# A graph layer and a mixture of experts on one core: the products H*S of groups 2 to 6 move from VectorE to GpSimd

## The chip, the cores and the metric

The kernel runs on 1 core of a Trainium2 chip. The metric is the device time of one execution in microseconds (us), lower is better. Names used below: TensorE is PE (its weight loads PEld), VectorE is DVE, ScalarE is ACT, GpSimd is POOL, SyncE is SP; "POOLq", "DVEq" are their sequencers. Source lines (L1141 and so on) are those of the kernel before; in the changed kernel VectorE's lines stand 9 further down.

## The reference

6250 nodes with 256 features each, 106250 directed edges (`src`, `dst`), 8 experts of which each node takes 2.

```
x = x + gnn(layernorm(x));  x = x + moe(layernorm(x))

gnn:  deg[i]  = edges with row i, at least 1
      H       = relu(X @ W_root + mean_of_neighbours(X) @ W_neigh + b)
      gg[i]   = sum over edges (i, c) of (H[i] - H[c])**2 / deg[i];   result tanh(gg)
moe:  probs = softmax(tokens @ router_w.T); the two largest, divided by their sum, are the shares
      out = tokens + sum over the two experts of share * (gelu(tokens @ w1[e] + b1[e]) @ w2[e] + b2[e])
```

## The kernel before

The nodes lie in 49 blocks of 128 rows (one row per partition), in `rows`, which holds for each block two fields of 256 floats and a column. Edges are sorted by node on the chip; two passes over 1856 entries each gather neighbour rows from DRAM by GpSimd's indirect DMAs into `ring` (16 slots), multiply them with a one-hot matrix on PE and add the result into `rows` on VectorE. These two passes fill the span to about 2283 us. The square of a difference is taken apart: with S the sum of neighbour rows H[c], Q that of their squares, and Hd a copy of H stored to DRAM (`h_rows`) and loaded back, the second pass leaves S in field 0 (the row's own part with its factor already in it) and Q in field 1, and gg needs Q - 2*H*S.

Behind the passes comes the part that the change touches, called the middle part here. It goes in 7 groups g of 7 blocks (1792 floats a partition), each step one instruction for the whole group or one for each block:

- `products_of(g)` (L1141, VectorE): field 0 times the reloaded H of the group (`hg`, three buffers: one in `hi_room`, two in `ring`), in place. `diffs(g)` (L1146): -2 times that plus field 1.
- ScalarE takes the tanh of the 7 blocks (`tanhs`, L749).
- `norm(g)` on VectorE: adds x (L1154, which counts `x1_ready` up), 7 statistics (L1157), 7 aggregations (L1161) and variance plus epsilon (L1165). ScalarE takes the square root of 7 numbers (`stds`, L753, for which it loads a function table first). `scale(g)` on VectorE: six small instructions from the reciprocal (L1172) to the shift (L1178), each waiting for the one before. ScalarE then writes the normed rows (`norms`, L758), PE transposes them (L1509), ScalarE copies the transposes (L767), PE makes the router's logits (L1519).
- `less_peak`, `shares` (L1188 to L1214), one and two groups behind, make softmax and the two picks. After groups 1, 4 and 6 the picks of a part (groups 0-1, 2-4, 5-6) are counted (`count_picks`), and `place_picks` (L1237 to L1250), standing after the scale of a later group, gives each pick its place in the expert buffers.

The order on VectorE is written out in a loop: norm(g), products_of(g+2), scale(g), place_picks and chunk_table if a part has been counted, diffs(g+2), less_peak(g-1), shares(g-2). Products and differences of groups 0 and 1 stand ahead of the loop. The first part's picks are placed at g = 4.

GpSimd's queue holds after the second gather pass only `send(0)`, `send(1)`, `send(2)` (L570: 28, 42 and 28 indirect DMAs that scatter normed rows to the expert buffers) and `fetch` (L581, the way back). send(0) waits for place_picks(0); the first expert chunk waits for all of send(0); send(1) waits for place_picks(1), which VectorE does after the first chunk's transposes. SP loads `hg` buffers again when `h_free` says that a product is done, and x when `x1_ready` says that an addition is done.

Of the kernel before, what the change touches and what calls it, by code (L numbers as in the profile page):

```python
# [7 lines left out]
D = 256  # L8
# [18 lines left out]
ENTRIES = LISTS * LIST_ENTRIES  # L27
# [28 lines left out]
TBLK = 7  # L56
TGRP = BLOCKS // TBLK
# [30 lines left out]
def gnn_moe(nc, x, src, dst, w_root, w_neigh, gnn_b, router_w, w1, b1, w2, b2, out):  # L88
# [6 lines left out]
    with ctx:  # L95
        def sb(name, shape, dt):
            return ctx.enter_context(nc.sbuf_tensor(name, shape, dt))
# [4 lines left out]
        def sem(name):  # L102
            return ctx.enter_context(nc.semaphore(name))
# [13 lines left out]
        rows = sb("rows", [P, BLOCKS, 2 * D + 1], f32)  # L117
# [69 lines left out]
        hg = (hflat[:, :].rearrange("p (j d) -> p j d", j=TBLK), hg1, hg2)  # L187
# [104 lines left out]
        rows_zero, oh_made, mult_done, added = sem("rows_zero"), sem("oh_made"), sem("mult_done"), sem("added")  # L292
# [9 lines left out]
        h_loaded = [sem(f"h_loaded{n}") for n in range(3)]  # L302
        x_loaded = [sem(f"x_loaded{n}") for n in range(2)]
        h_free, x1_ready, grp_done = sem("h_free"), sem("x1_ready"), sem("grp_done")
# [188 lines left out]
        def _(pool):  # L493
# [51 lines left out]
            for t in range(BLOCKS):  # L545
                normed(t)
                g, past = divmod(t - 2 * TBLK, TBLK)
# [14 lines left out]
            def send(j):  # L562
                first, blocks = TBLK * PART_FROM[j], PART_BLOCKS[j]
                pool.wait_ge(places_ready, j + 1)
                if j == 0:
                    pool.wait_ge(cleared, 16 * CLEARS)
                for r in range(TOP_K):
                    for b in range(blocks):
                        c = pick_column(first + b, r)
                        pool.indirect_dma_start(xc_dram[j], bass.IndirectOffsetOnAxis(ap=places[:, c:c + 1], axis=0),  # L570
                                                rows[:, first + b, D:2 * D], None).then_inc(sent[j], 16)

            def fetch(j):
# [3 lines left out]
                for g in range(PART_FROM[j], PART_FROM[j + 1]):  # L577
                    for t in range(g * TBLK, (g + 1) * TBLK):
                        for r in range(TOP_K):
# [2 lines left out]
                                                    bass.IndirectOffsetOnAxis(ap=places[:, c:c + 1], axis=0))\  # L582
                                .then_inc(y_last[t - first] if j == PARTS - 1 else y_in[g], 16)

            for j in range(PARTS):
                send(j)
            pool.wait_ge(sent[0], 16 * TOP_K * PART_BLOCKS[0])
# [226 lines left out]
        def _(dve):  # L814
# [290 lines left out]
            with dve.Fori(0, TGRP) as g:  # L1105
                for j in range(TBLK):
                    t = g * TBLK + j
                    own = rows[:, ds(t, 1), 0:D].rearrange("p a d -> p (a d)")
# [26 lines left out]
            def group_of(ap, g, lo):  # L1135
                return ap[:, g * TBLK:(g + 1) * TBLK, lo:lo + D]

            def products_of(g):
                dve.wait_ge(h_loaded[g % 3], 16 * (g // 3 + 1))
                own = group_of(rows, g, 0)  # L1140
                v.tensor_tensor(own, own, hg[g % 3], ALU.mult).then_inc(h_free, 1)  # L1141

            def diffs(g):
                dve.wait_ge(h_free, g + 1)
                own = group_of(rows, g, 0)
                v.scalar_tensor_tensor(own, own, -2.0, group_of(rows, g, D), ALU.mult, ALU.add).then_inc(u_ready, 1)  # L1146
# [3 lines left out]
            def norm(g):  # L1150
                dve.wait_ge(x_loaded[g % 2], 32 * (g // 2 + 1))
                dve.wait_ge(th_ready, TBLK * (g + 1))
                own = group_of(rows, g, 0)
                v.tensor_tensor(own, own, xg[g % 2], ALU.add).then_inc(x1_ready, 1)  # L1154
                dve.wait_ge(x1_ready, g + 1)
                for j in range(TBLK):
                    last = v.bn_stats(bn6[:, j, :], rows[:, g * TBLK + j, 0:D])  # L1157
                norm_link(last, g)
                v.sem_inc(tail_turn, 1)
                for j in range(TBLK):  # L1160
                    last = v.bn_aggr(mv[:, j, :], bn6[:, j, :])  # L1161
                norm_link(last, g)
                if g:
                    dve.wait_ge(sd_ready, g)
                v.tensor_scalar(col7(0), mv[:, :, 1], EPS, None, ALU.add).then_inc(var_ready, 1)  # L1165
# [3 lines left out]
            def scale(g):  # L1169
                cols = slice(g * TBLK, (g + 1) * TBLK)  # L1170
                dve.wait_ge(sd_ready, g + 1)
                scale_link(v.reciprocal(col7(2), col7(1)), g)  # L1172

                scale_link(v.tensor_tensor(col7(3), col7(2), col7(2), ALU.mult), g)
                scale_link(v.tensor_tensor(col7(3), col7(3), col7(0), ALU.mult), g)
                scale_link(v.tensor_scalar(col7(3), col7(3), -0.5, 1.5, ALU.mult, ALU.add), g)
                scale_link(v.tensor_tensor(rstd[:, cols], col7(2), col7(3), ALU.mult), g)
                v.scalar_tensor_tensor(nmr[:, cols], mv[:, :, 0], -1.0, rstd[:, cols], ALU.mult, ALU.mult).then_inc(coef_ready, 1)  # L1178
# [7 lines left out]
            def less_peak(g):  # L1186
                dve.wait_ge(lg_done, g + 1)
                peak_link(v.tensor_reduce(col7(6), logits, AX.X, ALU.max), g)  # L1188
                v.tensor_tensor(lg[:, 0, :, :], logits, wide(col7(6)), ALU.subtract).then_inc(lsub_ready, 1)
# [42 lines left out]
            def place_picks(j):  # L1232
                picks_before, picks_all = pick_sums(j)
                mask, scan = masks(j)
                columns = place_columns(j)
                dve.wait_ge(ptotals_done, j + 1)
                step(v.tensor_scalar(c8_i[:, :], picks_all, float(P - 1), None, ALU.add))  # L1237
                step(v.tensor_scalar(c8_i[:, :], c8_i[:, :], 7, None, ALU.arith_shift_right))
                step(v.tensor_copy(c8[:, 1, 0:N_EXP], c8_i[:, :]))
                step(v.memset(c8[:, 2, 0:1], 0.0))  # L1240
                step(v.tensor_tensor_scan(c8[:, 2, 1:N_EXP + 1], c8[:, 1, 0:N_EXP], c8[:, 1, 0:N_EXP], 0.0, ALU.add, ALU.max))
                step(v.scalar_tensor_tensor(c8[:, 3, 0:N_EXP], c8[:, 2, 0:N_EXP], float(P), picks_before,
                                            ALU.mult, ALU.add))
                for e in range(N_EXP):
                    last = v.tensor_tensor_scan(scan[:, e, :], mask[:, e, :], mask[:, e, :], c8[:, 3, e:e + 1],
                                                ALU.add, ALU.max)
                step(last)
                step(v.tensor_tensor(scan, scan, mask, ALU.mult))
                step(v.tensor_reduce(pick_pos[:, columns], scan.rearrange("p e c -> p c e"), AX.X, ALU.add))
                step(v.tensor_scalar(places[:, columns], pick_pos[:, columns], -1.0, None, ALU.add))  # L1250
                v.sem_inc(places_ready, 1)  # L1251

            def chunk_table(j):
                cap = PART_CAP[j]
                at_chunk = cmp_chunk.rearrange("p (m e) -> p m e", e=N_EXP)
                half = cap // 2
                for first, count in ((0, half), (half, cap - half)):
                    into = at_chunk[:, 0:count, :]
                    step(v.tensor_tensor(into, iota_row[0:1, first:first + count].unsqueeze(2).to_broadcast([1, count, N_EXP]),
                                         c8[0:1, 2, 0:N_EXP].unsqueeze(1).to_broadcast([1, count, N_EXP]), ALU.is_ge))  # L1260
                    step(v.tensor_reduce(exp_rowf[:, first:first + count], into, AX.X, ALU.add))
                step(v.tensor_scalar(exp_row[:, CAP_AT[j]:CAP_AT[j + 1]], exp_rowf[:, 0:cap], -1.0, float(N_EXP - 1),
                                     ALU.add, ALU.min))
                v.sem_inc(ct_ready, 1)
# [7 lines left out]
            counted = None  # L1272
            for g in range(TGRP):
                norm(g)
                if g + 2 < TGRP:
                    products_of(g + 2)
                scale(g)
                if counted is not None:
                    place_picks(counted)
                    chunk_table(counted)  # L1280
                    counted = None
                if g + 2 < TGRP:
                    diffs(g + 2)
                if g:
                    less_peak(g - 1)
                if g >= 2:
                    shares(g - 2)
                    counted = part_of_last.get(g - 2)
                    if counted is not None:
                        count_picks(counted)  # L1290
# [63 lines left out]
            for m in range(EXP_CHUNKS + 3):  # L1354
# [7 lines left out]
                g = blocks_done // TBLK  # L1362
# [250 lines left out]
```

## Time and profile before

| | us |
|---|---|
| median of 3 runs (lowest, highest) | 2705.53 (2703.8, 2707.12) |
| the profiled execution, its time | 2707.65 |
| the profiled execution, its span | 2704.6 |
| busy in the span: PE, DVE, ACT, POOL | 2105.2, 2098.3, 719.2, 1851.9 |
| mean granted clock of PE, as a share of full speed | 0.886 |

The span is what the trace shows from the first to the last instruction; 3.05 us lie around it. Busy time is an average over stages with different bounds. The middle part runs from 2283.8 us (the first product) to about 2404 us (the first expert chunk).

### The profile page before, as it was taken

The numbers are of one execution on the slowest core, as the hardware profiler recorded it, in microseconds if no ns is written. First come the engines' busy times: TensorE is split into PE (matmuls) and PEld (weight loads), VectorE is DVE, ScalarE is ACT, GpSimd is POOL, SyncE is SP. The second block draws the span as 40 slices with busy tenths as digits, with TensorE's granted clock in tenths as the row PEclk, the third lists the DMA queues.
The fourth block names the chain that finished last, engine by engine and source line by source line (L and its number), as shares of the span: only waits on it lengthen the run. The fifth ranks groups of instructions, "written<-read, shape, count | busy, mean of one in ns | idle before, by whom it ended". The sixth has DMA issues, their size and how long they took to land.

```text
span 2704.6 us, 42083 instructions
## 1 busy us (share of the span) xinstructions
PE 2105.2 (78%) x6300; PEld 1058.1 (39%) x6301; DVE 2098.3 (78%) x5514; ACT 719.2 (27%) x1950; POOL 1851.9 (68%) x1938
## 2 busy tenths in 40 slices
PE   1767767767777777766999999999999996679993
PEld 1633333333444444432222222222222222569992
DVE  8978887776677677668888888888888888876765
ACT  8611111000000000004333333333333333744440
POOL 1667777777777777766777777777777775067445
PEclk9967787877889898967999999999999999559996
DMA  4233333354444444335333333333333334347765
GB/s 117 92 93 102 103 101 101 105 144 127 133 145 145 145 145 145 105 102 161 105 105 105 105 105 104 105 104 105 105 105 105 105 105 146 109 136 236 216 195 171
DMA packets 189306, 337.36 MB, mean 125 GB/s; under 512 B 40165, under 2 KB 129447, under 8 KB 189223
## 3 DMA queue, kind: packets, MB, share of 16 engines
q0 software_dynamic: 89280, 243.91, 30.9%
q1 hardware_dynamic: 99943, 92.55, 10.7%
q8 instruction: 27, 0.44, 0.1%
q14 instruction: 56, 0.46, 0.1%
HBM read 273.02 MB, written 63.30 MB: 124 GB/s over the span
## 4 chain that ended last, share of the span: by engine, by line
POOL 39%; issue 18%; DMA 18%; PE 11%; DVE 3%; ACT 3%; ACTq 2%; POOLq 1%; DVEq 0%
POOL ring L523 33%; DMA ring<-h_rows,stage 9%; DMA ring<-xw_rows,stage 8%; PE ps L1442 7%; POOL expert_rows L570 4%; POOL rows L581 2%; PE ps L1553 2%; PE ps L1563 2%; ACTq L673 2%; ACT stage L667 1%; ACT ring L686 1%; PE ps L1541 0%; DVE rows L1109 0%; ACTq L667 0%; DVE rows L1141 0%
## 5 line engine op out<-in xcount | busy, mean ns | idle before, releaser
L1442 PE MATMUL ps<-ring,onehot 128*128 x3712 | 1669.8, 565 | 414.0 <-ACTq L688 240.0
L985 DVE TENSOR_TENSOR rows<-rows,ps 128x257 f32 (+1 forms) x1856 | 1030.0, 555 | 463.3 <-PE ps L1442 424.3
L1442 PEld LDWEIGHTS ps<-ring,onehot 128*128 128x128 f32 x3712 | 668.6, 211 | 1404.0 <-issue 1374.1
L523 POOL DMA_INDIRECT ring<-xw_rows,stage x832 | 800.7, 962 | 263.5 <-issue 228.3
L523 POOL DMA_INDIRECT ring<-h_rows,stage x832 | 791.1, 951 | 258.4 <-issue 227.6
L971 DVE TENSOR_SCALAR onehot<-iota_row,erow,nblk 128x128 f32<-128x128 f32 x1872 | 684.7, 366 | 2.4 <-issue 2.0
L686 ACT ACTIVATE ring<-ring 128x256 f32<-128x256 f32 x832 | 346.5, 417 | 653.6 <-DMA ring<-h_rows,stage 653.5
L667 ACT COPY stage<-idx_i 128x8 int32 (+1 forms) x208 | 40.8, 197 | 931.4 <-DMA ring<-xw_rows,stage 541.8
L570 POOL DMA_INDIRECT expert_rows<-rows,idx_i x98 | 100.5, 1026 | 123.5 <-DVEq L1251 94.3
L852 DVE TENSOR_TENSOR big<-big 128x256 f32<-128x256 f32 x448 | 177.0, 436 | 3.7
L581 POOL DMA_INDIRECT rows<-expert_results,idx_i x91 | 89.5, 983 | 95.4 <-DMA expert_results<-ring 55.2
L1553 PE MATMUL ps<-ring 128*128 128x128 f32 x952 | 129.9, 281 | 7.1 <-DVE ring L1314 3.9
L1563 PE MATMUL ps<-big,ring 128*128 x476 | 124.9, 386 | 0.1
L1553 PEld LDWEIGHTS ps<-ring 128*128 128x128 f32 x952 | 119.0, 196 | 8.9 <-DVE ring L1314 8.5
L801 ACT ACTIVATE ring<-ps,big 128x128 f32<-128x128 f32 x238 | 74.9, 365 | 149.0 <-PE ps L1553 148.0
L536 POOL TENSOR_SCALAR hi_room<-rows,rstd,nmr 128x256 f32<-128x256 f32 x49 | 39.5, 808 | 76.4 <-DVE nmr L1049 52.7
L1317 DVE COPY ring<-ps 128x256 f32<-128x256 f32 x119 | 50.3, 423 | 49.7 <-PE ps L1541 48.7
L1563 PEld LDWEIGHTS ps<-big,ring 128*128 128x128 f32 x476 | 82.9, 195 | 7.0 <-issue 0.4
L1314 DVE COPY ring<-big 128x512 f32 x119 | 52.3, 439 | 23.8 <-PE ps L1553 20.7
L1378 PE MATMUL ps<-ident,hi_room 128*128 128x128 f32 x98 | 19.6, 282 | 58.3 <-POOL hi_room L536 58.3
L1340 DVE SCALAR_TENSOR_TENSOR rows<-rows,share 128x256 f32<-128x256 f32 x91 | 43.9, 483 | 26.4 <-DMA rows<-expert_results,idx_i 24.9
L1509 PE MATMUL ps<-ident,rows 128*128 128x128 f32 x98 | 24.4, 428 | 47.6 <-ACT rows L758 44.2
(169 smaller groups left out, 1107.8 us busy)
## 6 DMA issues: line engine op xcount, KB each, us to landing
expert_rows<-zeros SPq DMA_DIRECT2D x17, 896.0 KB, 4.5
ring<-expert_rows SPq DMA_DIRECT2D x119, 128.0 KB, 2.6
expert_results<-ring SPq DMA_DIRECT2D x119, 128.0 KB
ring<-xw_rows,stage POOLq DMA_INDIRECT x832, 2.8
ring<-h_rows,stage POOLq DMA_INDIRECT x832, 2.7
xw_rows<-rows SPq DMA_DIRECT2D x7, 896.0 KB, 4.1
h_rows<-rows SPq DMA_DIRECT2D x7, 896.0 KB, 4.2
rows<-in_x SPq DMA_DIRECT2D x6, 896.0 KB, 11.1
```

What stands on the lines that cost most here:

```text
L523: pool.indirect_dma_start(ring[:, (slot + 1) % TURN, 0:D], None, table, bass.IndirectOffsetOnAxis(ap=stage[:, h, c:c + 1], axis=0))\
L570: pool.indirect_dma_start(xc_dram[j], bass.IndirectOffsetOnAxis(ap=places[:, c:c + 1], axis=0), rows[:, first + b, D:2 * D], None).then_in ...
L581: pool.indirect_dma_start(y_room(t, r), None, y_dram[j], bass.IndirectOffsetOnAxis(ap=places[:, c:c + 1], axis=0))\
L667: act.copy(stage[:, h, :], idx_i[:, ds(TURN * i + GROUP * h, GROUP)]).then_inc(staged, 1)
L686: act.activation(ring[:, room, D:2 * D], ring[:, room, 0:D], ACT.Square).then_inc(squared, 1)
L801: act.activation(hidT[:, par, f * P:(f + 1) * P], bank[2 + par][:, f * P:(f + 1) * P], ACT.Gelu, bias=b1_all[:, ds(e, 1), f]).then_inc(gel ...
L852: v.tensor_tensor(new[:, :, c, :], old[:, :, 0, :], old[:, :, 1, :], op).then_inc(sort_step, 1)
L971: v.tensor_scalar(onehot[:, slot // GROUP, slot % GROUP, :], iota_row[:, :], erow[:, ds(chunk, 1)], nblk[:, ds(k, 1)], ALU.subtract, ALU.i ...
L985: v.tensor_tensor(row, row, bank[(GROUP * h + c) % ACC_BUFS][:, 0:width], ALU.add).then_inc(added, 1)
L1442: mm(bank[s % ACC_BUFS][:, 0:width], onehot[:, h, c, :], ring[:, ds(chunks[c] % TURN, 1), 0:width].rearrange("p a d -> p (a d)"), start=Tr ...
L1553: last = mm(bank[2 + par][:, f * P:(f + 1) * P], w1_cur[:, par, k * D + f * P:k * D + (f + 1) * P], xcT[:, par, k * P:(k + 1) * P], start= ...
L1563: last = mm(bank[6 + par][:, 0:D], hidT[:, par, k * P:(k + 1) * P], w2_sb[:, ds(e, 1), k, :].rearrange("p a d -> p (a d)"), start=(k == 0) ...
```

## The change

`products_of` is written a second time, for GpSimd, and called there for groups 2 to 6 ahead of `send(0)`; the call in VectorE's loop is gone. Groups 0 and 1 stay on VectorE. GpSimd's product of group g waits for its `hg` buffer and for `x1_ready` to reach g - 1, which is the addition of group g - 2. The square root stays on ScalarE.

```
+            def products_of(g):
+                pool.wait_ge(h_loaded[g % 3], 16 * (g // 3 + 1))
+                pool.wait_ge(x1_ready, g - 1)
+                own = rows[:, g * TBLK:(g + 1) * TBLK, 0:D]
+                pool.tensor_tensor(own, own, hg[g % 3], ALU.mult).then_inc(h_free, 1)
+
+            pool.wait_ge(added, 2 * ENTRIES)
+            for g in range(2, TGRP):
+                products_of(g)
             for j in range(PARTS):
                 send(j)
...
             for g in range(TGRP):
                 norm(g)
-                if g + 2 < TGRP:
-                    products_of(g + 2)
                 scale(g)
```

On VectorE, in the middle part at g = 3, before (addition of x, statistics, variance, product of group 5, scale, difference of group 5):

```order
L1154 TENSOR_TENSOR rows<-rows,ring 128x7x256 [waits th_ready,x_loaded1,share_step]
L1157 BN_STATS big<-rows 128x6 [waits x1_ready]
L1157 BN_STATS big<-rows 128x6 x6
L1161 BN_AGGR mv<-big 128x2 [waits norm_step]
L1161 BN_AGGR mv<-big 128x2 x6
L1165 TENSOR_SCALAR t<-mv 128x7 [waits sd_ready,norm_step]
L1141 TENSOR_TENSOR rows<-rows,ring 128x7x256 [waits h_loaded2]
L1172 RECIPROCAL t<-t 128x7 [waits sd_ready]
L1174 TENSOR_TENSOR t<-t 128x7 [waits scale_step]
```

The same place on VectorE in the changed kernel, with its own line numbers:

```order
L1163 TENSOR_TENSOR rows<-rows,ring 128x7x256 [waits th_ready,x_loaded1,share_step]
L1166 BN_STATS big<-rows 128x6 [waits x1_ready]
L1166 BN_STATS big<-rows 128x6 x6
L1170 BN_AGGR mv<-big 128x2 [waits norm_step]
L1170 BN_AGGR mv<-big 128x2 x6
L1174 TENSOR_SCALAR t<-mv 128x7 [waits sd_ready,norm_step]
L1181 RECIPROCAL t<-t 128x7 [waits sd_ready]
L1183 TENSOR_TENSOR t<-t 128x7 [waits scale_step]
```

The product between variance and reciprocal is gone; nothing else on VectorE has moved. On GpSimd, between the gather loop's end and the first scatter (a piece of the difference):

```order
 L528 COMPARE_AND_BRANCH
+L589 TENSOR_TENSOR rows<-rows,ring 128x7x256 [waits x1_ready,h_loaded2,added]
+L589 TENSOR_TENSOR rows<-rows,hi_room 128x7x256 [waits x1_ready,h_loaded0]
+L589 TENSOR_TENSOR rows<-rows,ring 128x7x256 [waits x1_ready,h_loaded1]
+L589 TENSOR_TENSOR rows<-rows,ring 128x7x256 [waits x1_ready,h_loaded2]
+L589 TENSOR_TENSOR rows<-rows,hi_room 128x7x256 [waits x1_ready,h_loaded0]
 L570 DMA expert_rows<-rows,idx_i 4480x256 [waits cleared,places_ready]
```

Five products now stand ahead of send(0) in GpSimd's queue, each behind its own two waits. PE, ScalarE and SP keep their order.

## Rows read from the trace of the kernel before

**Rows 1.** The page: granted PE clock in 40 slices; the last chain's shares by engine.
```profile
PEclk9967787877889898967999999999999999559996
...
POOL 39%; issue 18%; DMA 18%; PE 11%; DVE 3%; ACT 3%; ACTq 2%; POOLq 1%; DVEq 0%
```

**Rows 2.** VectorE's timeline, g = 0: start us, duration us, engine, line, operation, [idle before].
```profile
2292.88 2.02 DVE L1154 TENSOR_TENSOR rows<-rows,ring 128x1792 f32<-128x1792 f32 x1
2294.94 2.38 DVE L1157 BATCH_NORM_STATS2 big<-rows 128x6 f32<-128x256 f32 x7
...
2298.16 2.02 DVE L1141 TENSOR_TENSOR rows<-rows,ring 128x1792 f32<-128x1792 f32 x1
2300.10 0.20 DVE L1172 RECIPROCAL t<-t 128x7 f32<-128x7 f32 x1
2300.33 0.17 DVE L1174 TENSOR_TENSOR t<-t 128x7 f32<-128x7 f32 x1
```

**Rows 3.** The same timeline, the reciprocals of g = 1 and g = 2.
```profile
2314.57 0.20 DVE L1172 RECIPROCAL t<-t 128x7 f32<-128x7 f32 x1 [4.12 <-ACT t L753]
...
2327.83 0.20 DVE L1172 RECIPROCAL t<-t 128x7 f32<-128x7 f32 x1 [2.51 <-ACT t L753]
```

**Rows 4.** The same timeline, g = 3, then g = 4 with the end of place_picks(0).
```profile
2337.05 2.38 DVE L1157 BATCH_NORM_STATS2 big<-rows 128x6 f32<-128x256 f32 x7
...
2342.21 0.20 DVE L1172 RECIPROCAL t<-t 128x7 f32<-128x7 f32 x1
...
2352.14 2.39 DVE L1157 BATCH_NORM_STATS2 big<-rows 128x6 f32<-128x256 f32 x7
...
2357.30 0.20 DVE L1172 RECIPROCAL t<-t 128x7 f32<-128x7 f32 x1
...
2362.05 0.18 DVE L1250 TENSOR_SCALAR idx_i<-big 128x28 int32<-128x28 f32 x1
```

**Rows 5.** ScalarE's timeline, the square root of g = 3.
```profile
2340.83 0.21 ACT L753 ACTIVATE t<-t 128x7 f32<-128x7 f32 x1
```

**Rows 6.** VectorE's timeline, g = 5, where no product stands.
```profile
2372.16 2.39 DVE L1157 BATCH_NORM_STATS2 big<-rows 128x6 f32<-128x256 f32 x7
...
2375.30 0.18 DVE L1165 TENSOR_SCALAR t<-mv 128x7 f32<-128x7 f32 x1
2375.76 0.20 DVE L1172 RECIPROCAL t<-t 128x7 f32<-128x7 f32 x1 [0.28 <-ACT t L753]
```

**Rows 7.** GpSimd's timeline: first and last of send(0)'s 28, first of send(1).
```profile
2362.57 1.01 POOL L570 DMA_INDIRECT expert_rows<-rows,idx_i  x1 [84.60 <-DVEq L1251]
...
2399.79 0.97 POOL L570 DMA_INDIRECT expert_rows<-rows,idx_i  x1 [0.30 <-issue]
2410.42 1.17 POOL L570 DMA_INDIRECT expert_rows<-rows,idx_i  x1 [9.66 <-DVEq L1251]
```

**Rows 8.** GpSimd's elementwise work: groups by line, and L536 in ns min/median/max.
```profile
L556 POOL MEMSET rows<- 128x1792 f32 x7 | 11.2, 1595 | 16.9 <-DVE rows L1109 16.9
...
L509 POOL MEMSET zeros<- 128x256 f32 x1 | 0.3, 311 | 0.1
...
L536 POOL TENSOR_SCALAR hi_room<-rows,rstd,nmr x49: 557/805/1085, 56.8 to 125.1; 128x256 f32<-128x256 f32 x49
```

**Rows 9.** VectorE beside GpSimd near 118 us, and the same CAST again at 555.9.
```profile
117.14 1.60 POOL L542 MEMSET rows<- 128x1799 f32 x1
117.43 0.35 DVE L890 TENSOR_REDUCE entry_f<-hi_room 128x4 f32<-128x192 f32 x1
117.82 0.94 DVE L891 CAST entry_i<-entry_f 128x4 int32<-128x4 f32 x1
...
555.90 0.17 DVE L891 CAST entry_i<-entry_f 128x4 int32<-128x4 f32 x1
```

**Rows 10.** GpSimd beside a VectorE transpose, timeline near 107 us.
```profile
106.89 0.56 POOL L536 TENSOR_SCALAR hi_room<-rows,rstd,nmr 128x256 f32<-128x256 f32 x1 [0.29 <-PE ps L1378]
106.91 0.71 DVE L858 STREAM_TRANSPOSE big<-big 128x512 f32<-128x512 f32 x1
```

**Rows 11.** SP's load of group 2's H: its issue, and its KB and us to landing.
```profile
2285.22 0.50 SPq L404 DMA_DIRECT2D ring<-h_rows  x1
...
ring<-h_rows SPq DMA_DIRECT2D x1, 896.0 KB, 8.9
```

**Rows 12.** VectorE's timeline, the first combination of part 0's second group.
```profile
2541.03 1.01 DVE L1340 SCALAR_TENSOR_TENSOR rows<-rows,share 128x256 f32<-128x256 f32 x2 [0.35 <-DMA rows<-expert_results,idx_i]
```

## The prediction, made before the run

> **What bounds the kernel now.** I read the page's chain of work first: GpSimd's indirect DMAs carry it [rows 1]. The change leaves both gather passes alone, so only the stretch from 2283.8 us on can move. There I read the timelines of the engines, to see on which of them each event of the middle part waits, and how its end hands over to the expert part. The hand-over is send(0): its first scatter starts at 2362.57, after GpSimd has sat idle for 84.60 us for the picks' places; the last of its 28 starts at 2399.79, the first expert chunk needs them all, and send(1) starts at 2410.42, behind work that needs that chunk [rows 7]. After that the chain is GpSimd's queue without a gap through send(1), send(2) and the first fetch, until VectorE waits 0.35 us for it at 2541.03 [rows 12]. So what the change does to the end is what it does to the end of place_picks(0), at 2362.23 now [rows 4], as long as the other side of the expert part keeps pace.
>
> Up to that point VectorE's loop passes five groups, and they are bound differently. At g = 0 the statistics start at 2294.94, the product at 2298.16, the reciprocal at 2300.10, with no wait shown: 5.16 us from statistics to reciprocal, and the product is what fills the end [rows 2]. At g = 1 and g = 2 the reciprocal starts only after an idle of 4.12 and 2.51 us for ScalarE's square root [rows 3]: the product is hidden there, and ScalarE, whose queue holds tanh, two table loads, norm and copies for each group, sets the pace. At g = 3 and g = 4 VectorE is again the later one: 2337.05 to 2342.21 and 2352.14 to 2357.30, twice 5.16 us [rows 4]. From place_picks(0) on VectorE has no product in either kernel, and this section moves as a whole.
>
> **The change part by part.**
>
> *Removed.* Five products of 2.02 us on VectorE, 10.1 us of busy time. Only three (g = 0, 3, 4) stand where VectorE is the later one. What such a place costs without a product is shown at g = 5: statistics at 2372.16, reciprocal at 2375.76, 3.60 us, with the square root's round trip in it [rows 6]. So a group can give back at most 5.16 - 3.60 = 1.56 us. At g = 1 and 2 nothing is given back, but what g = 0 gave is carried through, since ScalarE's next work hangs on the scale of g = 0. At g = 3 ScalarE has a floor too: its square root runs at 2340.83 for 0.21 us right behind its table load [rows 5], so the reciprocal can't come before about 2341.07 less what g = 0 gave.
>
> *Added on GpSimd.* Five products, each starting behind an addition of x on VectorE, that is, exactly when the statistics of the same g start. The hop from VectorE to GpSimd is at most the 0.34 us between the end of L1250 and the first scatter, which holds an instruction more [rows 4, 7], and at least nothing; I take 0.1. The buffer of group 2 lands 8.9 us after its issue at 2285.22, at 2294.1 [rows 11], 0.8 us ahead of the addition's end.
>
> *How long is a product there?* The trace has no product on GpSimd. A memset of 1792 takes 1.60 us and one of 256 takes 0.31: 0.84 ns an element and 0.10 fixed, writing only. A tensor_scalar of 256, one input, takes 0.557 at best: 1.79 ns an element behind the same fixed part [rows 8]. For 1792 elements one input would thus take 3.3 us; a second input read after the first adds at most another 0.84 ns an element, 4.8 us. I take the middle, 4.05 us. Above both stands 7 times the tensor_scalar's median, 5.6 us, since its maximum is 1.085 and it clearly is held by something at times [rows 8]. The Trainium skill (GPSIMD Engine Reference, Elementwise side-by-side cycle accounting) measures a two-input add of 2048 floats at 4497 ns and VectorE at 2293; scaled to 1792 that is an estimate of 3.94 us, by which the sum below would be 2.5 us instead of 2.1. No row here shows it.
>
> *Who is held meanwhile?* Near 118 us a CAST of four numbers on VectorE takes 0.94 us beside a GpSimd memset and ends 0.02 us after it, where the same CAST takes 0.17 us elsewhere; a TENSOR_REDUCE beside the same memset takes 0.35 us, and GpSimd's tensor_scalar is at its shortest, 0.56, beside a transpose [rows 9, 10]. So some small VectorE instructions wait for the whole GpSimd instruction, and one-input streams of another kind don't. The Trainium skill (SBUF — State Buffer, Who interferes with whom) says that copy, cast and tensor_scalar in two-port modes, and two-input instructions beside a GpSimd instruction that reads, fully block against it, while other one-input instructions don't; the CAST and the reduce of rows 9 agree. In the new order the 7 statistics and 7 aggregations are of the unheld kind, the variance (L1165, a tensor_scalar of 7 numbers, like the CAST in kind) comes 3.14 us after the statistics' start [rows 6], and GpSimd's product ends at 0.1 + 4.05 = 4.15. I take it that L1165 is held to there. Then it ends at about 4.17, and the reciprocal follows 0.28 us later as at g = 5 (2375.48 to 2375.76) [rows 6]: 4.45 us.
>
> *The sum.* g = 0: 5.16 - 4.45 = 0.71 us. g = 3: VectorE's way gives 2337.05 - 0.71 + 4.45 = 2340.79 and ScalarE's floor 2340.36, so the reciprocal is 1.42 us earlier than 2342.21. g = 4: another 0.71, together 2.13 us; place_picks(0) and send(0) start that much earlier. The last product ends some 5 us ahead of the first scatter, so it doesn't delay it. The differences on VectorE wait for the product of their group; it has ended before the scale, so they cost nothing. With a product of 3.3 us the sum is 1.46, then 2.60 at g = 3 (the floor binds), then 4.06; with one of 4.8 it is -0.12. The profiled execution would go from 2707.65 to about 2705.5; the median of the runs lies 2.12 us lower than that execution, at 2705.53, and goes to 2703.4. 0.2% is 5.4 us, about what a measurement of this kernel can tell from no change, so this is no change that the times can show.
>
> **The rivals.**
>
> *Small instructions hardly held.* If L1165 slips through and only the two-input instructions of the scale (L1174 stands 0.23 us behind the reciprocal [rows 2]) wait for the product's end, the stall is 4.17 - 3.83 = 0.34 at g = 0 and 4 and none at g = 3, and the gain 3.6 us; with nothing held it is 1.56 + 1.14 + 1.56 = 4.3. Time 2701.3 to 2701.9. For it: GpSimd's own fixed part may let a small instruction in. Against it: the CAST.
>
> *The statistics are held (the other side).* No statistic runs beside GpSimd in the trace. If GpSimd's product gets in after the first of the seven and the others wait for its end, the variance starts at 4.15 + 3.14 - 0.34 = 6.95 and the reciprocal at 7.41 after the statistics' start, 2.25 us later than now at each of g = 0, 3 and 4; at g = 1 and 2 ScalarE's lateness still covers it. Slower by 6.7 us, 2712.3. It decides against the kernel as soon as more than about 1.8 us a group is lost. Against it: the reduce and the transpose of rows 9 and 10, also one-input streams.
>
> *The product is much longer.* At 5.6 us with L1165 held, the reciprocal comes at 6.04, 0.88 us later than now, three times: 2708.2. Break-even is a product of 4.76 us. The tensor_scalar's median speaks for it, but its long ones stand beside a queue of two-input VectorE instructions, and here VectorE runs one-input ones.
>
> *The gain is given back in the expert part.* The first chunks run at half the clock (slices 35 and 36 of the page [rows 1]); VectorE's side of the expert part is only 0.35 us ahead of GpSimd's chain at 2541 [rows 12]. If the clock rose at the same time as now and not earlier, the 2.1 us won would be spent at half speed and half of it lost: 2704.5.
>
> **How the numbers follow.** L1165 held, product of 3.3 to 4.8 us, 2701.5 to 2705.7: 0.42, the likeliest, 2703.4. Little or nothing held, 2701.3 to 2701.9: 0.26. Statistics held, 2712.3: 0.12. Long product, 2708.2: 0.12. Given back, 2704.5: 0.08. The range 2700.0 to 2709.5 takes all but the held statistics and something on either side, since three runs of the kernel before already lie 3.3 us apart. Faster than 2700.1 needs more than any case gives: 0.05, for what the hand-over may add. Slower than 2710.9 is the held statistics alone: 0.11. The rest, 0.84, is the same.
>
> **What the new profile would show.** Right: five POOL TENSOR_TENSOR of 3.3 to 4.8 us, each starting within 0.3 us of the statistics; L1165's counterpart (L1174 there) lengthened from 0.17 to about 1 us at g = 0, 3, 4, ending with the product; reciprocals 0.7, 0.7, 0.7, 1.4 and 2.1 us earlier at g = 0 to 4; the first scatter near 2360.4, its idle still ending on VectorE's places. Wrong: statistics that take much more than 2.4 us for seven, a product that ends after the reciprocal was due in the old kernel, a difference waiting for GpSimd, a first scatter earlier by a different amount than the first chunk, or the end moving otherwise than send(0).

## The result and the profile after

| | before | changed |
|---|---|---|
| median of 7 runs each, alternating (lowest, highest), us | 2708.02 (2703.8, 2710.89) | 2719.92 (2715.01, 2721.14) |
| ratio, 95% interval | | 1.0043 [1.0034, 1.0052] |
| span of the profiled execution, us | 2704.6 | 2717.8 |
| first product / first scatter of send(0) in it, us | 2283.91 / 2362.57 | 2298.47 / 2375.26 |
| from the first scatter to the end of the span, us | 342.0 | 342.5 |

The changed kernel is slower by 0.43%, 11.9 us. The forecast was 2703.4 us with a range up to 2709.5: it is wrong. The table says where to look. The middle part is 1.87 us shorter (78.66 to 76.79 us from the first product to the first scatter), the expert part is as long as it was, and the middle part *begins* 14.56 us later, in a stretch whose instructions nobody had edited.

First the page of the changed kernel, to be held against [rows 1]: the clock, the last chain by engine, and the two largest groups of GpSimd (busy us and mean ns behind the bar).

```profile
PEclk9967777867888889877999999999999999569996
...
POOL 39%; DMA 19%; issue 17%; PE 11%; ACT 3%; DVE 2%; ACTq 2%; POOLq 1%; DVEq 0%
...
L523 POOL DMA_INDIRECT ring<-xw_rows,stage x832 | 808.4, 972 | 261.9 <-issue 229.5
L523 POOL DMA_INDIRECT ring<-h_rows,stage x832 | 798.2, 959 | 258.4 <-issue 228.0
```

Nothing here stands out by itself: the chain is GpSimd's DMAs as before. The same two groups on the page of the kernel before:

```profile
L523 POOL DMA_INDIRECT ring<-xw_rows,stage x832 | 800.7, 962 | 263.5 <-issue 228.3
L523 POOL DMA_INDIRECT ring<-h_rows,stage x832 | 791.1, 951 | 258.4 <-issue 227.6
```

GpSimd is busy with them for 14.8 us more in the changed kernel. The instructions on the tile `ring` on GpSimd, of the kernel before (duration in ns: least/median/greatest, then first and last start in us):

```profile
L523 POOL DMA_INDIRECT ring<-xw_rows,stage x832: 942/946/1230, 144.5 to 1199.5; - x167
L523 POOL DMA_INDIRECT ring<-h_rows,stage x832: 942/946/3872, 1233.7 to 2277.0; - x167
```

and of the changed kernel:

```profile
L523 POOL DMA_INDIRECT ring<-xw_rows,stage x832: 949/954/1227, 145.7 to 1207.1; - x167
L523 POOL DMA_INDIRECT ring<-h_rows,stage x832: 949/954/3871, 1241.4 to 2291.9; - x167
```

The median of the 1664 gathers is 8 ns longer and the shortest one 7 ns longer, so this is a level and no tail. 1664 times 8 ns is 13.3 us. From its first gather to its last the first pass takes 6.4 us more and the second 7.2, 13.6 together; 1.2 us lie ahead of the first gather, and the rest, 0.2 us less, between and behind the passes. That makes the 14.56 us; with -1.87 in the middle part and +0.5 behind it, it is the span's 13.2.

Then the middle part, whose total is near the forecast. GpSimd's timeline in the changed kernel, the five products and the first scatter (start us, duration us, [idle before]); it answers to [rows 7]:

```profile
2309.79 3.62 POOL L589 TENSOR_TENSOR rows<-rows,ring 128x1792 f32<-128x1792 f32 x1 [16.98 <-DVE rows L1163]
2318.94 3.64 POOL L589 TENSOR_TENSOR rows<-rows,hi_room 128x1792 f32<-128x1792 f32 x1 [5.53 <-DVE rows L1163]
2333.80 3.72 POOL L589 TENSOR_TENSOR rows<-rows,ring 128x1792 f32<-128x1792 f32 x1 [11.22 <-DVE rows L1163]
2351.09 3.73 POOL L589 TENSOR_TENSOR rows<-rows,ring 128x1792 f32<-128x1792 f32 x1 [13.58 <-DVE rows L1163]
2365.16 3.63 POOL L589 TENSOR_TENSOR rows<-rows,hi_room 128x1792 f32<-128x1792 f32 x1 [10.34 <-DVE rows L1163]
2375.26 1.04 POOL L570 DMA_INDIRECT expert_rows<-rows,idx_i  x1 [6.47 <-DVEq L1260]
```

VectorE's timeline beside the first of them (g = 0), then beside the last (g = 4), with the start of place_picks(0); it answers to [rows 2, 4, 6]:

```profile
2309.64 2.38 DVE L1166 BATCH_NORM_STATS2 big<-rows 128x6 f32<-128x256 f32 x7
2312.18 0.58 DVE L1170 BATCH_NORM_AGGREGATE mv<-big 128x2 f32<-128x6 f32 x7 [0.15 <-DVE big L1166]
2312.79 0.65 DVE L1174 TENSOR_SCALAR t<-mv 128x7 f32<-128x7 f32 x1
2313.71 0.20 DVE L1181 RECIPROCAL t<-t 128x7 f32<-128x7 f32 x1 [0.27 <-ACT t L762]
...
2365.05 2.39 DVE L1166 BATCH_NORM_STATS2 big<-rows 128x6 f32<-128x256 f32 x7
...
2368.20 0.62 DVE L1174 TENSOR_SCALAR t<-mv 128x7 f32<-128x7 f32 x1
2369.09 0.20 DVE L1181 RECIPROCAL t<-t 128x7 f32<-128x7 f32 x1 [0.27 <-ACT t L762]
...
2370.14 0.17 DVE L1187 SCALAR_TENSOR_TENSOR nmr<-mv,rstd 128x7 f32<-128x7 f32 x1
2371.10 0.17 DVE L1246 TENSOR_SCALAR big<-ps 128x8 int32<-128x8 f32 x1 [0.79 <-PE ps L1535]
```

The seven statistics take 2.38 us beside the product as they did without one. The variance (L1174) takes 0.65 us, not 0.18 [rows 6], and ends at 2313.44, 0.03 us after the product's end at 2313.41. The reciprocal follows 0.27 us later, 4.07 us behind the statistics' start, where it stood 5.16 us behind it [rows 2]. And at 2371.10 there is a wait that was not foreseen: place_picks(0) waits 0.79 us for PE.

### The profile page after: what moved, and what is told of

It reads as the page before. It is cut to its first block, busy times and chain, and to the rows that moved or that the text cites. A ratio compares the mean times of both kernels' runs of the same rounds, so it can differ in the third digit from the quotient of the medians.

```text
span 2717.8 us, 42088 instructions
## 1 busy us (share of the span) xinstructions
PE 2116.4 (78%) x6300; PEld 1066.4 (39%) x6301; DVE 2095.5 (77%) x5509; ACT 719.0 (26%) x1950; POOL 1885.3 (69%) x1943
## 4 chain that ended last, share of the span: by engine, by line
POOL 39%; DMA 19%; issue 17%; PE 11%; ACT 3%; DVE 2%; ACTq 2%; POOLq 1%; DVEq 0%
POOL ring L523 35%; DMA ring<-h_rows,stage 10%; DMA ring<-xw_rows,stage 8%; PE ps L1449 4%; PE ps L1560 3%; PE ps L1570 3%; POOL rows L581 2%; ACTq L682 2%; POOL expert_rows L570 1%; ACT stage L676 1%; PE ps L1548 1%; ACT ring L695 1%; ACT rows L767 0%; DVE rows L1118 0%; POOLq L528 0%
## 5 line engine op out<-in xcount | busy, mean ns | idle before, releaser
L1449 PEld LDWEIGHTS ps<-ring,onehot 128*128 128x128 f32 x3712 | 677.8, 213 | 1407.8 <-issue 1375.1
L523 POOL DMA_INDIRECT ring<-xw_rows,stage x832 | 808.4, 972 | 261.9 <-issue 229.5
L523 POOL DMA_INDIRECT ring<-h_rows,stage x832 | 798.2, 959 | 258.4 <-issue 228.0
L581 POOL DMA_INDIRECT rows<-expert_results,idx_i x91 | 89.0, 978 | 96.5 <-DMA expert_results<-ring 55.2
L570 POOL DMA_INDIRECT expert_rows<-rows,idx_i x98 | 100.4, 1025 | 45.4 <-issue 29.0
L536 POOL TENSOR_SCALAR hi_room<-rows,rstd,nmr 128x256 f32<-128x256 f32 x49 | 40.3, 824 | 76.8 <-DVE nmr L1058 53.2
```

The source lines that it names most:

```text
L523: pool.indirect_dma_start(ring[:, (slot + 1) % TURN, 0:D], None, table, bass.IndirectOffsetOnAxis(ap=stage[:, h, c:c + 1], axis=0))\
L581: pool.indirect_dma_start(y_room(t, r), None, y_dram[j], bass.IndirectOffsetOnAxis(ap=places[:, c:c + 1], axis=0))\
L1449: mm(bank[s % ACC_BUFS][:, 0:width], onehot[:, h, c, :], ring[:, ds(chunks[c] % TURN, 1), 0:width].rearrange("p a d -> p (a d)"), start=Tr ...
```

## The experiments: which part of the change makes the gathers longer

Every ratio below is to the kernel before, run in turn with it on the same chip. The first four ask whether the result repeats, and divide the change into "products gone from VectorE" and "products added on GpSimd".

**e1 and e2, both kernels once more.** 

> The kernel before, word for word, profiled beside the changed kernel on one chip. The middle part of the changed kernel is already 1.9 us shorter than before; what made the whole slower are gathers of the two passes (L523), at a median of 954 ns in its trace against 946 in that of before. Theory A (the changed program makes each gather's issue longer): here 946 ns, minimum 942, first product near 2284 us, and no difference to the kernel before in the timed rounds. Theory B (it is the chip or the execution, not the program): 954 ns here too when the changed kernel has 954 on this chip, and the timed ratio of the two kernels moves from run to run.

> The changed kernel, word for word, on the same chip. Theory A: gathers at 954 ns, minimum 949, first product near 2298 us, 8 to 12 us slower than before. Theory B: gathers as long as in the copy of before that runs beside it, and the whole 1.9 us faster than before, as the middle part is.

e1: 2703.86 us (10 runs), ratio 0.9996 [0.9986, 1.0006]; gathers 942/946 ns. e2: 2717.04 us (5 runs), ratio 1.0041 [1.0027, 1.0055]; gathers 949/954 ns. The two levels repeat.

**e3, the kernel before with five one-column products on GpSimd ahead of send(0)**; VectorE keeps all its products:

```
+            pool.wait_ge(added, 2 * ENTRIES)
+            for u in range(5):
+                pool.tensor_tensor(zero_col[:, u:u + 1], zero_col[:, 5:6], zero_col[:, 6:7], ALU.mult)
             for j in range(PARTS):
                 send(j)
```

> The kernel before with five one-column products on GpSimd ahead of send(0) added, which compute nothing that is used; VectorE's work is unchanged. Theory A1 (it is the GpSimd program that got five instructions of this kind): gathers 954 ns, and some 12 to 14 us slower than before, with a middle part as long as before. Theory A2 (it is VectorE's program, five instructions shorter, or where the code lies): gathers 946 ns and no change within 2 us. Theory B: gathers as in the copy of before on this chip, no change.

2719.56 us, ratio 1.0049 [1.0032, 1.0065]; gathers 949/953 ns; the middle part stays as before (78.60 us). So it is not the size of the products, their operands or their overlap with VectorE.

**e4, the other half alone:** the calls of `products_of(g + 2)` gone from VectorE and put nowhere (the products of groups 2 to 6 are left out).

> The kernel before with the products of groups 2 to 6 left out (only h_free is counted up in their place), nothing on GpSimd: what the middle part can gain at most from their removal. Middle part: every L1165 at 0.17 to 0.19 us, reciprocal 3.60 us after the statistics' start at g = 0 and 4, place_picks(0) 4.0 to 4.3 us earlier from the first product on. Theory A1: gathers 946 ns, whole time 4 us less than before. Theory A2 (VectorE's program made the gathers longer): gathers 954 ns and 8 to 10 us slower than before. The outputs lack the factor H in groups 2 to 6.

2701.53 us, ratio 0.9987 [0.9977, 0.9996]; gathers 942/946 ns, middle part 74.15 us. Taking the products away costs nothing in the passes; adding them on GpSimd does.

**e5, e6 and e9: which instruction, and how many.** The edit of e3 with five one-column memsets (e5), with one product (e6), and with one `tensor_copy` (e9) in their place.

> The kernel before with five one-column memsets on GpSimd ahead of send(0), where the five one-column products stood: GpSimd's program gets the same number of instructions, of a kind that it has already. If the length or the layout of GpSimd's program makes the gathers longer: 953 to 954 ns at the median, 13 us slower. If the kind of instruction does it (a product, a kind that GpSimd's program of before does not hold): 946 ns and no change.

> The kernel before with a single one-column product on GpSimd ahead of send(0). If the kind does it: gathers 953 to 954 ns and 13 us slower, as with five. If the count does it: a fifth, under 948 ns and about 3 us slower, or none.

> The kernel before with one one-column tensor_copy on GpSimd ahead of send(0), another kind that its program of before does not hold. If any new kind makes the gathers longer: a median above 950 ns and over 5 us slower. If it is the two-input product alone: 946 ns and no change.

| | median us | ratio | gathers, least/median ns |
|---|---|---|---|
| e5, five memsets | 2704.69 | 1.0000 [0.9991, 1.0010] | 942/946 |
| e6, one product | 2719.61 | 1.0055 [1.0040, 1.0070] | 949/953 |
| e9, one copy | 2720.13 | 1.0052 [1.0035, 1.0069] | 947 to 949/954 |

One product of one column, executed for 0.22 us at 2294 us, lengthens 1664 instructions that ran before it, and one copy does the same. Five memsets, a kind that stands ahead of the passes already, do nothing. So neither the number of instructions nor the wait ahead of them makes the difference, and nothing that GpSimd executes behind the passes can: it is which kinds of instruction the program holds, and where.

**e10, e11 and e14: does the number of kinds count?** These stand on e8 (below, gathers 942/946): e10 writes 0.5 by a memset where GpSimd's norm (`tensor_scalar`, L536) stood, so the first layer's norm is left out; e11 makes the two masks `upper` and `ident` on VectorE, so `affine_select` is gone from GpSimd; e14 does both.

> The reordered kernel (all products on VectorE) with GpSimd's 49 tensor_scalar instructions of the first norm replaced by memsets to a constant, so that this kind is gone from its program; the normed rows are left out, the output is not the reference's. If the gathers' length hangs on the number of kinds in the program: a median below 946 ns, by some 8 ns or so. If only the product is special: 946 ns.

> The reordered kernel with the two masks (upper triangle and identity) made on VectorE by comparing two ramps, so that affine_select is gone from GpSimd's program. If the number of kinds counts: gathers below 946 ns and the whole up to 13 us less than the reordered kernel. If only the product is special: 946 ns and within 2 us of the reordered kernel, 2700 to 2702.

> The reordered kernel with both tensor_scalar (the first norm, left out: memsets of a constant in its place, so the output is not the reference's) and affine_select (masks on VectorE) gone from GpSimd's program. If the number of kinds counts in steps of which one alone was too few: gathers at 938 to 940 ns. If only added kinds cost: 946 ns.

2700.05, 2703.36 and 2702.12 us, ratios 0.9978 [0.9969, 0.9988], 0.9987 [0.9978, 0.9997] and 0.9979 [0.9970, 0.9989]; the gathers' medians are 946 to 947 ns in all three. Fewer kinds make them no shorter: 946 ns is not one step of a stair. The times of e10 and e14 are no gain, since the norm is missing.

**e12, the changed kernel with the masks on VectorE** (as in e11; nothing left out).

> The changed kernel with the two masks made on VectorE, so that affine_select leaves GpSimd's program as the product enters it: as many kinds of instruction as before. If the number of kinds makes the gathers longer: 946 ns again, and the whole 2 us less than before, what the middle part gives. If any kind that is new to this program costs: 954 ns, 12 us slower than before.

2703.84 us, ratio 0.9989 [0.9979, 0.9998]; gathers 942/947 ns, middle part 76.35 us. The five products stand behind the passes and the gathers are short all the same.

**e13 and e17, one one-column product ahead of the passes,** in the kernel before: e13 ahead of the two masks, e17 behind them.

```
             step(pool.memset(zero_col[:, :], 0.0))
+            step(pool.tensor_tensor(neg_half[:, 0:1], zero_col[:, 5:6], zero_col[:, 6:7], ALU.mult))
```

> The kernel before with one one-column product near the start of GpSimd's program, ahead of its first DMA and of its norm. If it is the presence of the kind anywhere: gathers 954 ns, 13 us slower. If it is where a kind appears for the first time (before, all kinds but the DMAs come ahead of the passes; the added ones came behind them): 946 ns and no change.

> The kernel of before, with one one-column product of GpSimd behind the two mask instructions and ahead of the passes. If first use ahead of the passes is what counts: 946 ns and no change from before (2707 us). If the product must come ahead of the masks: 954 ns and 2719 us.

2707.52 and 2704.76 us, ratios 0.9999 [0.9989, 1.0008] and 0.9999 [0.9990, 1.0008]; gathers 942/947 and 942/946 ns. The same instruction that costs 13 us behind the passes costs nothing ahead of them, on either side of the masks.

**e15 and e18, the cure and its control.** e15 is the changed kernel with e13's line added; e18 the changed kernel with a one-column memset at that place instead. They differ in the operation of one instruction, executed 3.5 us into the span (193 ns as a product, 98 ns as a memset).

> The changed kernel, with one one-column product of GpSimd added near the start of its program. If what counts is that the operation is first used ahead of the passes: gathers back at 942 and 946 ns, first product near 2283, first scatter near 2360, and 2704 to 2706 us beside 2707 of before. If what counts is that a product stands behind the passes while the masks are made on GpSimd too: gathers at 949 and 954 ns and 2719 us still.

> The changed kernel with one one-column memset of GpSimd at the place where e15 has the product: one instruction more ahead of the passes, of a kind used there already. If the operation's first use ahead of the passes is what counts: 954 ns gathers and 2717 us, as the changed kernel. If any shift of what stands ahead of the passes does it: 946 ns and 2702 us, as e15.

The tile `ring` on GpSimd, of e15 (its gathers stand on L524, its products on L590):

```profile
L524 POOL DMA_INDIRECT ring<-xw_rows,stage x832: 942/946/1229, 145.7 to 1198.0; - x167
L524 POOL DMA_INDIRECT ring<-h_rows,stage x832: 942/946/3871, 1231.9 to 2274.5; - x167
L590 POOL TENSOR_TENSOR rows<-rows,ring x3: 3619/3718/3720, 2292.2 to 2333.5; 128x1792 f32<-128x1792 f32 x3
```

and of e18:

```profile
L524 POOL DMA_INDIRECT ring<-xw_rows,stage x832: 949/953/1227, 146.0 to 1204.2; - x167
L524 POOL DMA_INDIRECT ring<-h_rows,stage x832: 949/953/3871, 1238.1 to 2288.2; - x167
```

e15: 2702.32 us, ratio 0.9989 [0.9980, 0.9998]. e18: 2717.70 us, ratio 1.0042 [1.0028, 1.0055]. An instruction more ahead of the passes does nothing; the *operation*, used once ahead of them, takes the whole loss away, with the five real products left where the change put them. With it the change makes the kernel 0.11% faster.

## The experiments: what the middle part is worth

**e7, the changed kernel with its waits in pairs:** groups 3 and 4 start behind the addition of g = 1, groups 5 and 6 behind that of g = 2.

```
-                pool.wait_ge(x1_ready, g - 1)
+                pool.wait_ge(x1_ready, (1, 2, 2, 3, 3)[g - 2])
```

> The changed kernel with GpSimd's products behind the additions of groups 0, 1, 1, 2, 2 instead of 0, 1, 2, 3, 4, so that two products run where VectorE idles for ScalarE and none beside the statistics of g = 3 and 4. If a product holds VectorE's variance instruction to its end: that instruction takes 0.6 to 0.7 us at g = 0 and 0.19 at g = 3 and 4, and place_picks(0) comes 3.5 to 4 us earlier after the first product than before (1.9 in the changed kernel). If the hold is worth nothing: 1.9 us again. The gathers at 954 ns either way, so 2 us less than the changed kernel and still 9 to 11 us slower than before.

2715.25 us, ratio 1.0039 [1.0024, 1.0054]: still the long gathers (949/953), but four of the five products now lie beside g = 1 and 2, where VectorE waits for ScalarE anyway [rows 3], and the variance at g = 3 and 4 takes 0.17 us: where no product runs beside it, it is not held. The middle part is 76.34 us, only 0.26 to 0.45 us less than the changed kernel's 76.60 and 76.79, where 1.6 to 2.1 were expected, because the wait for PE ahead of place_picks(0) grows to 1.25 us.

**e16, e7 with e13's line,** as e15 is to the changed kernel.

> As e15, with the waits in pairs as in e7. First use ahead of the passes counts: about 2704 us, near 0.3 us less than e15, gathers at 946 ns. A product behind the passes counts: 2717 us.

2701.67 us, ratio 0.9986 [0.9977, 0.9995]; gathers 942/946 ns, middle part 76.15 us. The interval holds e15's ratio too.

**e8, no GpSimd at all:** the kernel before with its VectorE products in another order, group 2's behind scale(0), groups 3 and 4 at g = 1, 5 and 6 at g = 2.

```
+            PRODUCTS_AT = {1: (3, 4), 2: (5, 6)}
             for g in range(TGRP):
                 norm(g)
-                if g + 2 < TGRP:
-                    products_of(g + 2)
+                for p in PRODUCTS_AT.get(g, ()):
+                    products_of(p)
                 scale(g)
+                if g == 0:
+                    products_of(2)
```

> The kernel before with all products on VectorE, in other places: group 2's behind the scale of g = 0, those of groups 3 and 4 ahead of the scale of g = 1, 5 and 6 ahead of that of g = 2, where VectorE idles 4.12 and 2.51 us. Nothing on GpSimd. If the middle part is understood: reciprocals at g = 0, 3 and 4 come 1.6, 2.7 and 4.3 us earlier, first scatter 4.3 us earlier after the first product, gathers 946 ns, whole time 4 us less than before. If a displaced product turns into a wait at g = 1 or 2: 2 us of it or none.

2700.96 us, ratio 0.9988 [0.9979, 0.9997], middle part 75.97 us. The middle part is 2.69 us shorter than before, not the 4.3 expected; here too place_picks(0) waits 1.25 us for PE. It is as much as e15 and e16 give, with no second engine: what the change had to gain was a better place for the products. e8, e15 and e16 compute everything and beat both kernels, by 0.11 to 0.14% against the one before; their intervals don't tell them apart.

**The third bound.** PE's timeline near the hand-over of e8: transposes, the router's logits of g = 3, and the two matmuls of the picks' totals:

```profile
2339.28 3.58 PE L1512 MATMUL ps<-ident,rows 128*128 128x128 f32 x14 [3.00 <-ACT rows L758]
2343.38 6.14 PE L1522 MATMUL ps<-rw_sb,onehot 128*128 128x8 f32 x28 [0.52 <-ACT onehot L767]
2349.37 0.57 PE L1530 MATMUL ps<-big,upper 128*128 128x8 f32 x2
2349.80 0.57 PE L1531 MATMUL ps<-big,ones 128*128 128x8 f32 x2
```

and of e4:

```profile
2341.81 3.44 PE L1510 MATMUL ps<-ident,rows 128*128 128x128 f32 x14 [3.00 <-ACT rows L758]
2345.91 3.92 PE L1520 MATMUL ps<-rw_sb,onehot 128*128 128x8 f32 x28 [0.66 <-ACT onehot L767]
2349.68 0.57 PE L1528 MATMUL ps<-big,upper 128*128 128x8 f32 x2
```

VectorE's first instruction of place_picks(0) in e8:

```profile
2350.41 0.17 DVE L1237 TENSOR_SCALAR big<-ps 128x8 int32<-128x8 f32 x1 [1.25 <-PE ps L1531]
```

The totals stand behind the logits in PE's queue, and the 28 logit matmuls take 6.14 us. Windows of the same stretch show why they could take less. The columns are the window, busy us (count) of PE, its weight loads, VectorE, ScalarE and GpSimd, the granted clock, DMA share and GB/s. The changed kernel:

```profile
2360.00:2370.00 10.00, 9.41 (x42) 8.61 (x43) 9.05 (x44) 7.67 (x15) 3.63 (x1) 0.50 0.24 83
```

and e4:

```profile
2340.00:2350.00 10.00, 7.46 (x44) 6.80 (x44) 9.22 (x51) 9.28 (x18) 0.00 (x0) 0.67 0.15 43
```

At 0.50, the lower level of 1.2 GHz, the logits take 6.14 us; in e4 the clock rises within the window and they take 3.92, so place_picks(0) waits for nothing and e4's middle part is 4.5 us shorter than before's. That is 1.8 us beyond e8. e10 has e8's order on VectorE, and in it the same matmuls also ran in part at the higher clock: 3.93 us, no wait ahead of place_picks(0), middle part 74.28 us; in e11 and e14, with that order too, they took 6.14 us, place_picks(0) waited 1.25 us and the middle part was 75.67 and 75.58. In e13, which has the order of before, they took 3.29 us and gained nothing (78.69), since VectorE was the later one there. So PE's totals bind only once VectorE has become shorter, and then the clock counts. Why it rose in some executions and not in others was not tested.

## Why the prediction was wrong, step by step

**The step that failed** is the second sentence of the prediction: "The change leaves both gather passes alone, so only the stretch from 2283.8 us on can move." It was inferred from the order of instructions, which is indeed the same there, and it was not priced: no rival and no chance stood for it. The gathers are the same instructions and took 8 ns more at the median, 13.3 us in all (changed kernel, e2; by the least and median also e3, e6, e7, e9, e18; undone in e12, e15, e16). Why the place of an operation's first use does this stays open. The chance of 0.11 for slower was given to another mechanism, held statistics, which did not occur.

**The middle part's sum** was 2.13 us; the first scatter comes 1.87 us earlier relative to the first product (78.66 to 76.79), and 2.09 in e15 (76.57). With the gathers cured, the forecast's ratio, 2703.4 to 2705.53 or 0.9992, lies in e15's interval. Its terms:

- *The product:* 4.05 us taken, 3.62 to 3.73 measured, so a two-input GpSimd product of 1792 costs 2.02 to 2.08 ns an element, and the second input adds little to the 3.3 us worked out from [rows 8]. From the statistics' start to the product's: 0.1 taken, 0.10 to 0.15 measured (2309.64 to 2309.79 at g = 0). The Trainium skill (GPSIMD Engine Reference, Elementwise side-by-side cycle accounting) led to an estimate of 3.94 us, 6 to 9% above these rows; the rows decide.
- *Who is held:* the variance to the product's end, the statistics and aggregations not at all, as taken from the CAST and the reduce of [rows 9]. The reciprocal then stands 4.07 us behind the statistics' start at g = 0 (4.13 at g = 3, 4.04 at g = 4), 4.45 forecast; the difference is the product's. The Trainium skill (SBUF — State Buffer, Who interferes with whom) has tensor_scalar among the operations that can take the port pair shared with GpSimd, and one-input instructions outside these modes not contending; by that rule L1174 is held and the statistics are not, and this trace agrees (0.65 and 2.38 us).
- *Reciprocals*, earlier relative to the first product: 0.95, 0.93, 0.95, 1.65 and 2.77 us at g = 0 to 4, where 0.7, 0.7, 0.7, 1.4 and 2.1 were forecast. The pattern is right, three places that give and two that carry through, but the steps are made otherwise. The three places give 1.09, 1.03 and 1.12 us (5.16 less 4.07, 4.13 and 4.04). At g = 0, 0.15 is lost ahead of them, in the wait for the load of H (1.03 us where it was 0.88). At g = 3, 0.33 is lost ahead of the statistics: they start 0.62 us earlier and not 0.95, mostly by a pause of 0.23 us among the picks of g = 2, which no term foresaw. ScalarE's floor did not bind at g = 3: with 0.95 from g = 0 it allowed 2.09 there, and in the changed kernel the square root waited 0.44 us for the variance (in e4, with no product at all, it did bind; the reciprocal waited 0.71 us for ScalarE):

```profile
2354.88 0.21 ACT L762 ACTIVATE t<-t 128x7 f32<-128x7 f32 x1 [0.44 <-DVE t L1174]
```

- *The hand-over:* of the 2.77 us only 1.87 reach the scatter. "place_picks(0) and send(0) start that much earlier" had two bounds in mind, VectorE and ScalarE; PE's totals are a third, 0.28 us ahead of their reader already in the kernel before (matmuls' end 2358.14, L1237 at 2358.42). They come 1.64 us earlier (2371.06 in the changed kernel), as the reciprocal of g = 3 does and not as that of g = 4, so with the 0.24 us that VectorE had in hand only 1.87 get through. That the total came within 0.3 us of the forecast is in part luck: the reciprocal of g = 4 gave 0.64 us more than forecast, by the shorter product, and this wait took 0.90 back.

**The rivals.** *Hardly held:* no, the variance was held. *Statistics held:* no, 2.38 us for seven in both kernels. *Long product:* no, 3.73 at most. *Given back in the expert part:* 342.0 and 342.5 us behind the first scatter. The 0.5 us are less than what two executions of the kernel before differ by (342.0, and 343.3 in e1), though `fetch` does pay: 91 of its DMAs (L581) went from a median of 947 to 958 ns, 1.0 us. In e12, e15 and e16 it is 341.9 to 342.1. So nothing shows that the 2 us won were given back there.

## What to carry to other kernels

Compare the duration of the instructions that were *not* edited first of all: 8 ns on each of 1664 DMAs cannot be seen on a page of one kernel, and it is more than six times what the edit itself gained. Where a GpSimd queue with many indirect DMAs bounds the kernel, an operation that is new to GpSimd can have a price apart from its own duration (here product and copy, not memset, and with the masks made on VectorE not the product either); try it with one one-column instruction of that operation, behind the loops and ahead of them, before judging the real change. And before moving work to another engine, look for a stretch on its own engine where a wait covers it: here that gave the same within the intervals (e8).

## What the runs showed of the hardware

GpSimd's indirect DMAs have levels that depend on which operations the program holds and where, not on what runs beside them. Medians in ns:

| | gathers (L523) | scatters (L570) | fetches (L581) |
|---|---|---|---|
| before, e1, e5, e8: masks on GpSimd, no product | 946 | 971 to 972 | 946 to 948 |
| changed, e2, e3, e6, e18: product first used behind the passes | 953 to 954 | 971 to 974 | 957 to 960 |
| e15, e16: product ahead of the passes, and the five | 946 | 960 | 946 |
| e12: no masks on GpSimd, product first used behind | 947 | 962 | 948 |
| e13, e17: product ahead, none behind | 946 to 947 | 971 to 972 | 947 to 949 |

"First used ahead of the passes" is enough (e15 and e16, with e18 as the control) but, by e12, not needed: without the two masks a product behind the passes costs nothing, while removing the masks from a kernel without a product (e11) changes nothing. The scatters have a second level of their own, 11 ns lower, which appears with the real products in e12, e15 and e16 and not in the changed kernel. Whether it is a matter of how GpSimd's code is arranged, no row shows; the mechanism is open. Whether operations other than product and copy do it was not tried.
